# Attention scores on TensorE: the product with the keys' low parts as two 64-row products on separate row halves

## The chip, the cores and the metric

One NeuronCore of a Trainium2 chip runs the whole kernel. The metric is the device time of one execution in microseconds (us); lower is better. Of the core's engines, TensorE (PE) multiplies, VectorE (DVE), ScalarE (ACT) and GpSimd (POOL) do the element work, and SyncE (SP) issues transfers.

## What is computed

A transformer block over an image of 48 x 48 tokens with 768 channels and 12 heads of 64 channels: layer norm, attention with relative position terms, projection, layer norm, MLP. What matters here is the attention:

```python
attn = einsum('bqc,bkc->bqk', q * scale, k)        # 12 heads, 2304 x 2304 scores each
attn = softmax(attn + rel_h + rel_w)               # relative position terms, one row and one column table
out  = einsum('bqk,bkc->bqc', attn, v)
```

All inputs and the output are 32-bit floats. The kernel multiplies in a rounded 32-bit format (fp32r) that keeps fewer bits. To come near full precision it splits an operand into a high part (the rounded value) and a low part (what the rounding left over) and adds up products of parts.

## The kernel before

Five stages run one after the other: norm and q, k, v products with splitting and spilling to DRAM (`phase_qkv`, to about 465 us), attention (`phase_attention`, about 465 to 1860 us), projection and second norm (to about 2040 us), MLP (to the end).

**Tiling of the attention.** A head has 2304 queries, taken in 6 groups of 384 (`NCH = 6`, `CH = 384`); 12 heads give 72 groups (`GROUPS`). A group g has 9 steps s: 3 query tiles of 128 (`qt`) times 3 key chunks of 768 (`c`, `KEYS = 2 * CH`). So there are 648 steps. In a step TensorE does, in this order:
- scores (L787): 4 products of 384 columns into the two PSUM banks of one `score_ps` buffer, one bank for each half j of the key chunk. The stationary operand is always the same 128 x 128 tile of `queries`: its rows 0 to 63 hold the high part of the head's 64 channels of q, rows 64 to 127 the low part. The moving operand is `keys`, whose rows 0 to 63 and 64 to 127 hold the same thing: first the keys' high part (part 0), then their low part (part 1). So part 0 gives q_hi x k_hi + q_lo x k_hi, and part 1 gives q_hi x k_lo + q_lo x k_lo, each over 128 rows.
- turns (L799): 6 transposes of 128 x 128 exponentials of a group before, into `turn_ps` (3 banks).
- products with the values (L812): 4 products of 384 columns, the exponentials' high and low parts for two tiles of keys, into `out_ps`.
- in step 4 of a group also 3 small products that fold the two halves of the output (L780).

Turns and value products lag the scores by 11 and 12 steps (`earlier`). Around them, in the order of each engine's own list: POOL adds the position terms into `bias` (L753, two instructions a step), DVE adds scores and bias and takes the maximum (L836) and then computes two low parts `pT_lo` (L846), ACT copies two high parts `pT_hi` out of `turn_ps` (L886) and takes the exponential (L898). Semaphores tie them: TensorE may write `score_ps` for step n once DVE has finished step n - 2, and turns tile kt once the low part of tile kt - 3 is made.

**Loops.** `groups` writes out groups 0 to 3, loops over pairs of groups (a body of 18 steps, 34 rounds), and writes out two more for the tail. All engines use it. Where keys are addressed, TensorE works out `slot` from the loop counter, since the keys of two heads lie in two slots of `keys` (`[P, 4 * TOK]`, two slots of 2 x 2304 columns).

**Transfers.** SP loads each group's `queries` in two transfers (L578, high part to rows 0 to 63, low part to rows 64 to 127) and six of position terms (L593), and each head's `keys` in four transfers of 64 x 2304 (L687), one head ahead. The first head's keys and first groups' queries are loaded while `phase_qkv` ends (`load_first_keys`, `load_queries`).

Of the kernel before, what the change touches and what calls it, by code (L numbers as in the profile page):

```python
# [14 lines left out]
P = 128  # L15
GRID = 48
TOK = GRID * GRID
C = 768
NH = 12
# [22 lines left out]
def wait(eng, sem, value):  # L42

    if isinstance(value, int) and value <= 0:
        return
    eng.wait_ge(sem, value)
# [43 lines left out]
def phase_qkv(nc, io, con, scr, front):  # L90
# [11 lines left out]
    with ExitStack() as ctx:  # L102
# [78 lines left out]
        with nc.Block() as block:  # L181

            @block.sync
            def _(sp):
# [72 lines left out]
                for half in range(2):  # L257
                    for t in range(TT):
                        if half == 1 and t == 1:

                            sp.wait_ge(v_mm, TT)
                            for s in range(3):
                                sp.wait_ge(out[s], 16 * 24)
                            for s in range(2):
                                sp.wait_ge(g_out[s], 16 * 2 * 2 + 16)
                            load_queries(sp, scr, front, 0, 0)
                            load_terms(sp, scr, front, 0, 0)
                        if half == 1 and t in (3, 5, 7, 9):
                            load_first_keys(sp, scr, front, (t - 3) // 2)
                        if half == 1 and t == 11:  # L270
                            load_queries(sp, scr, front, 1, 0)
                            load_terms(sp, scr, front, 1, 0)
                        sp.wait_ge(v_lo, TT * half + t + 1)
                        dst = scr["v"][t * P:(t + 1) * P, half * (NH // 2):(half + 1) * (NH // 2), :, :]
                        sp.dma_start(dst, vparts[t % 3][:, :, :, :].bitcast(F32)).then_inc(v_out[t % 3], 16)
                        if t % 3:
                            store_rel(rel_round(4 + half, t // 3), t % 3 - 1)
# [296 lines left out]
def load_queries(sp, scr, front, gi, h):  # L574

    p = gi % 2
    for part in range(2):
        sp.dma_start(front["queries"][p][part * HD:(part + 1) * HD, :].bitcast(F32),  # L578
                     scr["qk"][0, part, ds(h * HD, HD), gi * CH:(gi + 1) * CH]).then_inc(front["q_in"][p], 16)


def load_terms(sp, scr, front, gi, h):
# [10 lines left out]
            sp.dma_start(front["terms"][p][:, a, j * GRID:(j + 1) * GRID], src).then_inc(front["rel_in"][p], 16)  # L593


def load_first_keys(sp, scr, front, i):

    dup, part = i // 2, i % 2
    sp.dma_start(front["keys"][dup * HD:(dup + 1) * HD, part * TOK:(part + 1) * TOK].bitcast(F32),
                 scr["qk"][1, part, 0:HD, :]).then_inc(front["k_first"], 16)  # L600


def phase_attention(nc, io, con, scr, front, nxt):
# [9 lines left out]
    with ExitStack() as ctx:  # L613
# [29 lines left out]
        def groups(eng, step):  # L643

            def group(g, p):
                for s in range(9):
                    step(g, p, s)

            for g in range(LOOP_FROM):
                group(g, g % 2)  # L650
            with eng.Fori(LOOP_FROM // 2, GROUPS // 2) as i:
                for p in range(2):
                    group(2 * i + p, p)
            for g in range(GROUPS, GROUPS + 2):
                group(g, g % 2)
# [12 lines left out]
        with nc.Block() as block:  # L668

            @block.sync  # L670
            def _(sp):
                def load_group(g, gi, h):
                    if isinstance(g, int) and g >= GROUPS:
                        return
                    wait(sp, scored, 9 * (g - 1))
                    wait(sp, biased, 9 * (g - 1))
                    passed(sp, sp_passed)
                    load_queries(sp, scr, front, gi, h)
                    load_terms(sp, scr, front, gi, h)

                def load_keys(h):
                    wait(sp, scored, 9 * NCH * (h - 1))
                    passed(sp, sp_passed)
                    slot = (h % 2) * 2 * TOK
                    for dup in range(2):
                        for part in range(2):
                            sp.dma_start(keys[dup * HD:(dup + 1) * HD, ds(slot + part * TOK, TOK)].bitcast(F32),  # L687
                                         scr["qk"][1, part, ds(h * HD, HD), :]).then_inc(k_in, 16)

                def load_values(h, j):  # L690

                    wait(sp, multiplied, TT * (NCH * h - 1) + 6 * (j + 1) if not isinstance(h, int) or h else 0)
                    passed(sp, sp_passed)
                    src = scr["v"][j * 6 * P:(j + 1) * 6 * P, ds(h, 1), :, :].rearrange("(t p) h a d -> p (t h) (a d)", p=P)
                    sp.dma_start(values[:, j * 6:(j + 1) * 6, :].bitcast(F32), src).then_inc(v_in[j], 16)

                def store(g, gi, h):
                    if none(g):
                        return
                    sp.wait_ge(normed, g + 1)  # L700
                    passed(sp, sp_passed)
                    dst = scr["o"][gi * CH:(gi + 1) * CH, ds(h * HD, HD)].rearrange("(a p) c -> p a c", p=P)
                    sp.dma_start(dst, o[gi % 2][:, :, :]).then_inc(o_out[gi % 2], 16)

                def head(h, more=True):
                    for gi in range(NCH):
                        g = NCH * h + gi
                        if not (isinstance(g, int) and g == 0):
                            load_group(g + 1, (gi + 1) % NCH, h + (gi + 1) // NCH)
                        store(g - 2, (gi - 2) % NCH, h + (gi - 2) // NCH)  # L710
                        later = not (isinstance(h, int) and h == 0)
                        if gi == 0 and later:
                            load_values(h, 0)
                            load_values(h, 1)
                        if gi == 1 and later:
                            load_values(h, 2)
                        if gi == 1 and more:
                            load_keys(h + 1)

                for j in range(3):  # L720
                    load_values(0, j)
                sp.dma_start(w_raw[:, :], io["w_proj"].rearrange("p k c -> p (k c)"))\
                    .then_inc(nxt["w_in"], 16)
                head(0)
                with sp.Fori(1, NH - 1) as h:
                    head(h)
                head(NH - 1, more=False)

                for s in range(2):
                    sp.wait_ge(o_out[s], 16 * (GROUPS // 2 - 1))  # L730
                sp.wait_ge(added, 9 * GROUPS)
                for t in range(2):
                    sp.dma_start(nxt["o"][t][:, :], scr["o"][t * P:(t + 1) * P, :]).then_inc(nxt["o_in"][t], 16)
                store(GROUPS - 2, NCH - 2, NH - 1)
                store(GROUPS - 1, NCH - 1, NH - 1)
                for s in range(2):
                    sp.wait_ge(o_out[s], 16 * GROUPS // 2)
# [21 lines left out]

            @block.tensor  # L760
            def _(pe):
                def step(g, p, s):
                    n, qt, c = 9 * g + s, s // 3, s % 3
                    bank = score_ps[(p + s) % 2]
                    if s == 0 and not none(g):
                        pe.wait_ge(q_in[p], 32 * (g // 2) + 32)
                        wait(pe, k_in, 64 * (g // NCH))
                    if isinstance(g, int) and g == 0 and s == 0:
                        pe.wait_ge(front["k_first"], 64)
                    if not none(g):  # L770
# [10 lines left out]
                                             oT[p][:, t * P:(t + 1) * P], con["fold"][:, :], start=True, stop=True)  # L781
                        last.then_inc(folded, 1)
                    if not none(g):
                        slot = ((g // NCH) % 2) * 2 * TOK
                        for part in range(2):
                            for j in range(2):
                                last = pe.matmul(bank[:, j, 0:CH], qg[p][:, qt * P:(qt + 1) * P],  # L787
                                                 keys[:, ds(slot + (part * TOK + c * KEYS + j * CH), CH)],
                                                 start=(part == 0), stop=(part == 1))
                        last.then_inc(scored, 1)  # L790
                    turn = earlier(g, p, s, 11)
                    if turn:
                        g2, p2, u = turn
# [9 lines left out]
                    if product:  # L803
                        g2, p2, u = product
                        if u % 3 == 0:
                            pe.wait_ge(v_in[u // 3], 16 * (g2 // NCH) + 16)
                        if u == 0:
                            wait(pe, oT_done, g2)
                        for kt in (2 * u, 2 * u + 1):
# [3 lines left out]
                                                 start=(kt == 0 and q == 0), stop=(kt == TT - 1 and q == 1))  # L813
                            last.then_inc(multiplied, 1)

                groups(pe, step)

            @block.vector
            def _(v):
# [566 lines left out]
def build(nc, io, out):  # L1386
    with ExitStack() as ctx:
        n = Names(nc, ctx)

        def dram(name, shape):  # L1390
# [19 lines left out]
        keys, small = n.sb("keys", [P, 4 * TOK], F32R), n.sb("queries", [P, 3, CH], F32R)  # L1410
        front = {
            "keys": keys, "queries": [small[:, i, :] for i in range(2)],
            "terms": [n.sb(f"rel{i}", [P, 3, 2 * GRID]) for i in range(2)],
            "q_in": [n.sem(f"at_q_in{i}") for i in range(2)], "rel_in": [n.sem(f"at_rel_in{i}") for i in range(2)],
            "k_first": n.sem("at_k_first"),
# [79 lines left out]
```

## Time and profile before

| what | us |
|---|---|
| median of 3 runs (lowest, highest) | 2936.22 (2934.45, 2940.63) |
| the profiled execution: its span, first to last instruction | 2933.5 |
| TensorE busy in the span | 2851.2 (97%) |
| VectorE busy | 1957.9 (67%) |
| ScalarE busy | 1566.9 (53%) |
| GpSimd busy | 1235.5 (42%) |

The span is one execution taken by the hardware profiler, and lies 2.7 us under the median of the runs. Busy time is that of instructions that do work on the engine. TensorE's instructions are pipelined: each is recorded for longer than the time until the next one may start, so the spacing of starts tells what one costs in a stream, and the recorded length tells how long after its start its result is there.

### The profile page before, as it was taken

The numbers are of one execution on the slowest core, as the hardware profiler recorded it, in microseconds if no ns is written. First come the engines' busy times: TensorE is split into PE (matmuls) and PEld (weight loads), VectorE is DVE, ScalarE is ACT, GpSimd is POOL, SyncE is SP. The second block draws the span as 40 slices with busy tenths as digits, with TensorE's granted clock in tenths as the row PEclk, the third lists the DMA queues.
The fourth block names the chain that finished last, engine by engine and source line by source line (L and its number), as shares of the span: only waits on it lengthen the run. The fifth ranks groups of instructions, "written<-read, shape, count | busy, mean of one in ns | idle before, by whom it ended". The sixth has DMA issues, their size and how long they took to land. (4 is left out here: it accounts for less than half of the span.)

```text
span 2933.5 us, 61870 instructions
## 1 busy us (share of the span) xinstructions
PE 2851.2 (97%) x18036; PEld 2806.7 (96%) x18036; DVE 1957.9 (67%) x4320; ACT 1566.9 (53%) x3444; POOL 1235.5 (42%) x1467
## 2 busy tenths in 40 slices
PE   5999998999999999999999999898999999999999
PEld 5999997999999999999999999798999999999999
DVE  7632325999999999999999999676434444443443
ACT  4333325888888888888888888533111111111110
POOL 3200005777777777777777777363000001000000
PEclk9999999999999999999999999999999999999999
DMA  5468785132131231231321310496210115210101
GB/s 163 157 195 249 242 237 165 24 73 61 34 70 35 60 72 32 60 72 23 72 62 32 70 35 23 135 301 226 86 47 33 48 48 198 75 48 32 48 17 49
DMA packets 259261, 272.07 MB, mean 93 GB/s; under 512 B 98240, under 2 KB 228800, under 8 KB 256000
## 3 DMA queue, kind: packets, MB, share of 16 engines
q1 hardware_dynamic: 249872, 229.99, 27.2%
q0 software_dynamic: 9328, 41.29, 4.5%
q8 instruction: 35, 0.57, 0.1%
q14 instruction: 26, 0.21, 0.0%
HBM read 172.36 MB, written 98.87 MB: 92 GB/s over the span
## 5 line engine op out<-in xcount | busy, mean ns | idle before, releaser
L753 POOL TENSOR_TENSOR pr_o<-rel 128x384 f32<-128x384 f32 x864 | 707.7, 840 | 238.1 <-DVE max L836 207.8
L886 ACT ACTIVATE pT_hi<-turn_ps 128x384 fp32r<-128x384 f32 x1296 | 566.0, 489 | 189.9 <-PE turn_ps L799 189.9
L846 DVE TENSOR_TENSOR pT_lo<-turn_ps,pT_hi 128x384 fp32r<-128x384 f32 x1296 | 659.1, 550 | 4.0 <-ACT pT_hi L886 2.9
L898 ACT ACTIVATE probs<-probs,negmax 128x768 f32<-128x768 f32 x648 | 608.3, 939 | 8.7 <-DVE negmax L850 8.7
L787 PE MATMUL score_ps<-keys,queries 128*128 (+1 forms) x2592 | 571.3, 341 | 11.8 <-PEq L181 6.7
L799 PE MATMUL turn_ps<-ident,probs 128*128 128x128 f32 x3888 | 531.6, 272 | 3.0 <-DVE pT_lo L846 2.8
L799 PEld LDWEIGHTS turn_ps<-ident,probs 128*128 128x128 f32 x3888 | 463.7, 140 | 27.6 <-DVE pT_lo L846 5.4
L812 PE MATMUL out_ps<-pT_hi,values 128*128 128x384 f32 x1296 | 489.5, 378 | 0.1
L787 PEld LDWEIGHTS score_ps<-keys,queries 128*128 128x128 f32 x2592 | 460.7, 189 | 15.5 <-issue 7.9
L836 DVE CUSTOM_DVE_ANT_0 probs<-score_ps,pr_o 128x768 f32<-128x768 f32 x432 | 411.4, 952 | 92.6 <-POOL pr_o L753 51.4
L812 PE MATMUL out_ps<-pT_lo,values 128*128 128x384 f32 x1296 | 435.2, 336 | 0.0
L753 POOL TENSOR_TENSOR bias<-rel 128x384 f32<-128x384 f32 x432 | 353.9, 840 | 103.2 <-DVE max L836 103.2
L1342 ACT ACTIVATE pr_o<-ml_h_ps,ml_b 128x384 f32<-128x384 f32 x96 | 55.7, 582 | 498.6 <-PE ml_h_ps L1160 498.6
L1263 POOL COPY ml_b<-mlp_b 128x3 f32<-128x3 f32 x16 | 5.5, 346 | 676.4 <-ACT pr_o L1342 663.7
L812 PEld LDWEIGHTS out_ps<-pT_lo,values 128*128 128x128 f32 x1296 | 246.1, 190 | 0.0
L812 PEld LDWEIGHTS out_ps<-pT_hi,values 128*128 128x128 f32 x1296 | 244.8, 189 | 0.5 <-DVE pT_lo L846 0.4
L346 PE MATMUL qkv_ps<-xT_hi,keys 128*128 (+1 forms) x864 | 234.3, 343 | 1.4 <-POOL keys L295 1.4
L1364 DVE TENSOR_TENSOR ml_acc<-ml_acc,ml_o_ps 128x384 f32<-128x384 f32 x192 | 106.4, 554 | 193.2 <-PE ml_o_ps L1310 193.2
L1375 DVE CAST ml_h_hi<-pr_o 128x384 fp32r<-128x384 f32 x144 | 52.2, 363 | 271.9 <-ACT pr_o L1342 271.9
L836 DVE CUSTOM_DVE_ANT_0 probs<-score_ps,bias 128x768 f32<-128x768 f32 x216 | 206.2, 954 | 25.3 <-PE score_ps L787 12.1
L1160 PE MATMUL ml_h_ps<-ml_xT,keys 128*128 128x384 f32 x864 | 155.8, 337 | 7.8 <-ACT pr_o L1342 7.8
L346 PEld LDWEIGHTS qkv_ps<-xT_hi,keys 128*128 128x128 f32 x864 | 161.0, 192 | 2.0 <-POOL keys L295 1.8
(142 smaller groups left out, 4823.3 us busy)
## 6 DMA issues: line engine op xcount, KB each, us to landing
qk_parts<-qkv_parts SPq DMA_DIRECT2D x72, 384.0 KB, 2.7
keys<-qk_parts SPq DMA_DIRECT2D x48, 576.0 KB, 8.8
ml_raw<-in_w_up SPq DMA_DIRECT2D x16, 1152.0 KB, 6.1
ml_raw<-in_w_down SPq DMA_DIRECT2D x16, 1152.0 KB, 5.4
rel_q<-qk_parts POOLq DMA_DIRECT2D x48, 288.0 KB, 4.8
v_parts<-qkv_parts SPq DMA_DIRECT2D x36, 384.0 KB, 3.8
queries<-qk_parts SPq DMA_DIRECT2D x144, 96.0 KB, 2.4
values<-v_parts SPq DMA_DIRECT2D x36, 384.0 KB, 3.5
```

Of the source, the lines that this page charges most:

```text
L346: last = pe.matmul(ps[oc][:, 0:CH], wt[:, w0:w0 + P], xt[:, k, ds(ch * CH, CH)], start=(k == 0 and q == 0), stop=(k == KC - 1 and q == 2))
L753: last = pool.tensor_tensor(bias[c][:, half * CH:(half + 1) * CH].rearrange("p (a h w) -> p a h w", h=BH, w=BW), rows, cols, ALU.add)
L787: last = pe.matmul(bank[:, j, 0:CH], qg[p][:, qt * P:(qt + 1) * P], keys[:, ds(slot + (part * TOK + c * KEYS + j * CH), CH)], start=(part ...
L799: last = pe.transpose(turn_ps[kt % 3][:, t * P:(t + 1) * P], probs[3 * p2 + t][:, kt * P:(kt + 1) * P], con["ident"][:, :])
L812: last = pe.matmul(out_ps[:, 0:CH], values[:, kt, :], part[kt % 6][:, :], start=(kt == 0 and q == 0), stop=(kt == TT - 1 and q == 1))
L836: v.tensor_tensor_reduce(out=probs[tile][:, c * KEYS:(c + 1) * KEYS].rearrange("p (a b) -> p a b", b=CH), in0=bank[:, :, 0:CH], in1=bias[c ...
L846: v.tensor_tensor(pT_lo[kt % 6][:, :], turn_ps[kt % 3][:, 0:CH], pT_hi[kt % 6][:, :].bitcast(F32), ALU.subtract).then_inc(lo_done, 1)
L886: act.activation(pT_hi[kt % 6][:, :], turn_ps[kt % 3][:, 0:CH], ACT.Copy).then_inc(hi_done, 1)
L898: act.activation(at, at, ACT.Exp, bias=nmax[tile][:, 0:1], accum_out=sums[p2][:, qt, c:c + 1]).then_inc(exped, 1)
L1160: last = pe.matmul(bank[:, 0:CH], w[:, w0:w0 + P], xT[:, part, k, :], start=(k == 0 and q == 0), stop=(k == KC - 1 and q == 2))
L1342: act.activation(y[f][:, :], h_ps[f][:, 0:CH], ACT.Gelu, bias=b1[(j // 3) % 2][:, f:f + 1]).then_inc(gelu, 1)
L1364: v.tensor_tensor(at, at, o_ps[r % 3][:, 0:CH], ALU.add).then_inc(added, 1)
```

## The change

The high parts of the keys are multiplied as before: two products over 128 rows, one for each PSUM bank. The low parts are multiplied with the high part of q alone, over 64 rows. The product for bank 0 uses rows 0 to 63 of `queries` and of `keys`; that for bank 1 uses rows 64 to 127 of `keys`, and a second copy of q's high part, `high_again`, which lies in rows 64 to 127 of a part of `keys` that is no longer used. The product of low with low parts is left out. For this the low keys are laid out anew: of each chunk of 768, the first 384 go to rows 0 to 63 and the second 384 to rows 64 to 127, so the two transfers of low keys carry half as much. Each group has one more transfer, for `high_again`. TensorE no longer uses `groups`: it writes out the 12 groups of two heads as one loop body (12 groups written out, 5 rounds of a body of 12 groups, two tail groups), so that the slot of the keys is a constant in the code. The other engines keep their loops.

```diff
@@ load_queries
     p = gi % 2
-    for part in range(2):
-        sp.dma_start(front["queries"][p][part * HD:(part + 1) * HD, :].bitcast(F32),
-                     scr["qk"][0, part, ds(h * HD, HD), gi * CH:(gi + 1) * CH]).then_inc(front["q_in"][p], 16)
+    both = front["queries"][p]
+    for to, part in ((both[0:HD, :], 0), (both[HD:P, :], 1), (front["high_again"][p], 0)):
+        sp.dma_start(to.bitcast(F32), scr["qk"][0, part, ds(h * HD, HD), gi * CH:(gi + 1) * CH])\
+            .then_inc(front["q_in"][p], 16)
@@ keys: load_key_part, for the first head and in load_keys for the others
-                    for dup in range(2):
-                        for part in range(2):
-                            sp.dma_start(keys[dup * HD:(dup + 1) * HD, ds(slot + part * TOK, TOK)].bitcast(F32),
-                                         scr["qk"][1, part, ds(h * HD, HD), :]).then_inc(k_in, 16)
+    half, part = i // 2, i % 2
+    to = front["keys"][half * HD:(half + 1) * HD, :]
+    src = scr["qk"][1, part, ds(h * HD, HD), :]
+    if part == 0:
+        sp.dma_start(to[:, ds(slot, TOK)].bitcast(F32), src).then_inc(sem, 16)
+    else:
+        sp.dma_start(to[:, ds(slot + TOK, TOK // 2)].bitcast(F32).rearrange("p (c t) -> p c t", t=CH),
+                     src.rearrange("p (c j t) -> p j c t", j=2, t=CH)[:, half, :, :]).then_inc(sem, 16)
@@ TensorE, scores of a step
-                        slot = ((g // NCH) % 2) * 2 * TOK
-                        for part in range(2):
-                            for j in range(2):
-                                last = pe.matmul(bank[:, j, 0:CH], qg[p][:, qt * P:(qt + 1) * P],
-                                                 keys[:, ds(slot + (part * TOK + c * KEYS + j * CH), CH)],
-                                                 start=(part == 0), stop=(part == 1))
-                        last.then_inc(scored, 1)
+                def scores(bank, p, qt, c, slot):
+                    at = slice(qt * P, (qt + 1) * P)
+                    for j in range(2):
+                        pe.matmul(bank[:, j, 0:CH], qg[p][:, at],
+                                  keys[:, slot + c * KEYS + j * CH:slot + c * KEYS + (j + 1) * CH],
+                                  start=True, stop=False)
+                    low = slice(slot + TOK + c * CH, slot + TOK + (c + 1) * CH)
+                    for j in range(2):
+                        half = slice(j * HD, (j + 1) * HD)
+                        high = qg[p][half, at] if j == 0 else front["high_again"][p][:, at]
+                        last = pe.matmul(bank[:, j, 0:CH], high, keys[half, low],
+                                         start=False, stop=True)
+                    return last
@@ TensorE, loops
-                groups(pe, step)
+                def pair_of_heads(first, head, count):
+                    for i in range(count):
+                        for s in range(9):
+                            step(first + i, i % 2, s, i, head)
+
+                pair_of_heads(0, 0, 2 * NCH)
+                with pe.Fori(1, NH // 2) as pair:
+                    pair_of_heads(2 * NCH * pair, 2 * pair, 2 * NCH)
+                pair_of_heads(GROUPS, NH, 2)
@@ build
+        "high_again": [keys[HD:P, 3 * TOK // 2 + i * CH:3 * TOK // 2 + (i + 1) * CH] for i in range(2)],
```

## Rows read from the trace of the kernel before

**Rows 1.** Busy time by stretch and engine, columns named in the second line.

```profile
core 0: us, PE busy (x) PEld busy (x) DVE busy (x) ACT busy (x) POOL busy (x), PEclk, DMA share, GB/s
540.00:1740.00 1200.00, 1200.00 (x8251) 1180.87 (x8251) 1105.64 (x2689) 1028.18 (x2314) 920.93 (x1125) 1.00 0.23 52
...
2040.00:2933.00 893.00, 890.15 (x5127) 889.83 (x5126) 369.88 (x663) 150.00 (x231) 15.94 (x29) 1.00 0.19 66
```

**Rows 2.** Timeline of one step, TensorE and its neighbours on VectorE: start, length, what.

```profile
1003.10 1.02 DVE L846 TENSOR_TENSOR pT_lo<-turn_ps,pT_hi 128x384 fp32r<-128x384 f32 x2
1003.19 0.88 PE L787 MATMUL score_ps<-keys,queries 128*128 x4
...
1003.91 0.81 PE L799 MATMUL turn_ps<-ident,probs 128*128 128x128 f32 x6
...
1004.29 0.96 DVE L836 CUSTOM_DVE_ANT_0 probs<-score_ps,pr_o 128x768 f32<-128x768 f32 x1
...
1004.46 0.19 PEld L812 LDWEIGHTS out_ps<-pT_hi,values 128*128 128x128 f32 x1
1004.48 0.42 PE L812 MATMUL out_ps<-pT_hi,values 128*128 128x384 f32 x1
1004.57 0.19 PEld L812 LDWEIGHTS out_ps<-pT_lo,values 128*128 128x128 f32 x1
...
1004.74 0.34 PE L812 MATMUL out_ps<-pT_lo,values 128*128 128x384 f32 x1
...
1004.91 0.34 PE L812 MATMUL out_ps<-pT_hi,values 128*128 128x384 f32 x1
...
1005.26 0.78 PE L780 MATMUL score_ps<-fold,oT 128*128 128x64 f32 x6
```

**Rows 3.** The same timeline, the fold of the next group, one period later.

```profile
1024.46 0.78 PE L780 MATMUL score_ps<-fold,oT 128*128 128x64 f32 x6
```

**Rows 4.** Chain that ended last, in order of time: TensorE in the MLP.

```profile
2059.67 6.24 PE ml_h_ps L1160 x36
```

**Rows 5.** Timeline of VectorE in step 4 of a group and after it.

```profile
1200.83 0.28 DVE L857 TENSOR_TENSOR o<-score_ps,rinv 128x128 f32<-128x128 f32 x1
...
1201.29 0.95 DVE L836 CUSTOM_DVE_ANT_0 probs<-score_ps,bias 128x768 f32<-128x768 f32 x1
...
1202.16 1.02 DVE L846 TENSOR_TENSOR pT_lo<-turn_ps,pT_hi 128x384 fp32r<-128x384 f32 x2
1203.10 0.15 DVE L850 TENSOR_REDUCE negmax<-max 128x1 f32<-128x3 f32 x1
1203.16 0.17 DVE L867 RECIPROCAL rinv<-total 128x3 f32<-128x3 f32 x1
1203.24 0.93 DVE L836 CUSTOM_DVE_ANT_0 probs<-score_ps,pr_o 128x768 f32<-128x768 f32 x1
```

**Rows 6.** Waits over the whole span: us in total, times, longest.

```profile
ACT pT_hi L886 <- PE turn_ps L799: 189.9, 573, 0.8
...
PE score_ps L787 <- PEq L181: 6.7, 1, 6.7
...
PE pr_o_ps L1039 <- PEq L668: 3.1, 1, 3.1
PE score_ps L787 <- DVE max L836: 5.0, 8, 0.7
```

**Rows 7.** The page's groups: the matmuls of the scores.

```profile
L787 PE MATMUL score_ps<-keys,queries 128*128 (+1 forms) x2592 | 571.3, 341 | 11.8 <-PEq L181 6.7
```

**Rows 8.** Timeline of TensorE in the first group, where only scores are computed.

```profile
473.20 0.96 PE L787 MATMUL score_ps<-keys,queries 128*128 128x384 f32 x4 [0.62 <-DVE max L836]
474.80 0.98 PE L787 MATMUL score_ps<-keys,queries 128*128 128x384 f32 x4 [0.64 <-DVE max L836]
```

**Rows 9.** SP: its transfers of queries (ns min/median/max of an issue), and its waits.

```profile
L578 SPq DMA_DIRECT2D queries<-qk_parts x114: 475/502/536, 612.1 to 1688.0; - x114
...
SPq L52 <- DVE o L859: 515.3, 72, 18.7
...
SPq L52 <- PE score_ps L787: 249.3, 58, 8.6
```

**Rows 10.** DMA issues on the page: KB each, median us from issue to landing.

```profile
keys<-qk_parts SPq DMA_DIRECT2D x48, 576.0 KB, 8.8
...
queries<-qk_parts SPq DMA_DIRECT2D x144, 96.0 KB, 2.4
```

More of the change, by code:

```diff
@@ L268, in _ @@
                         if half == 1 and t in (3, 5, 7, 9):
[L269 removed]
+                            load_key_part(sp, scr, front, 0, 0, (t - 3) // 2, front["k_first"])
                         if half == 1 and t == 11:
@@ L593, in load_terms, with load_key_part @@
             sp.dma_start(front["terms"][p][:, a, j * GRID:(j + 1) * GRID], src).then_inc(front["rel_in"][p], 16)
[L596 to L600, printed above, removed]
+def load_key_part(sp, scr, front, slot, h, i, sem):
+    half, part = i // 2, i % 2
[6 more added lines that the diff above has]
+                     src.rearrange("p (c j t) -> p j c t", j=2, t=CH)[:, half, :, :]).then_inc(sem, 16)
 def phase_attention(nc, io, con, scr, front, nxt):
@@ L684, in load_keys @@
                     slot = (h % 2) * 2 * TOK
-                    for dup in range(2):
-                        for part in range(2):
-                            sp.dma_start(keys[dup * HD:(dup + 1) * HD, ds(slot + part * TOK, TOK)].bitcast(F32),
-                                         scr["qk"][1, part, ds(h * HD, HD), :]).then_inc(k_in, 16)
+                    for i in range(4):
+                        load_key_part(sp, scr, front, slot, h, i, k_in)
                 def load_values(h, j):
@@ L761, in _, with step @@
             def _(pe):
-                def step(g, p, s):
+                def scores(bank, p, qt, c, slot):
[11 more added lines that the diff above has]
+                    return last
+                def step(g, p, s, i, head):
                     n, qt, c = 9 * g + s, s // 3, s % 3
@@ L765, in step @@
                     if s == 0 and not none(g):
-                        pe.wait_ge(q_in[p], 32 * (g // 2) + 32)
-                        wait(pe, k_in, 64 * (g // NCH))
+                        pe.wait_ge(q_in[p], 48 * (g // 2) + 48)
+                        wait(pe, k_in, 64 * (head + i // NCH))
                     if isinstance(g, int) and g == 0 and s == 0:
@@ L783, in step @@
                     if not none(g):
-                        slot = ((g // NCH) % 2) * 2 * TOK
-                        for part in range(2):
-                            for j in range(2):
-                                last = pe.matmul(bank[:, j, 0:CH], qg[p][:, qt * P:(qt + 1) * P],
-                                                 keys[:, ds(slot + (part * TOK + c * KEYS + j * CH), CH)],
-                                                 start=(part == 0), stop=(part == 1))
-                        last.then_inc(scored, 1)
+                        scores(bank, p, qt, c, (i // NCH % 2) * 2 * TOK).then_inc(scored, 1)
                     turn = earlier(g, p, s, 11)
@@ L805, in step @@
                         if u % 3 == 0:
-                            pe.wait_ge(v_in[u // 3], 16 * (g2 // NCH) + 16)
+                            back = -((s - 12) // 9)
+                            pe.wait_ge(v_in[u // 3], 16 * (head + (i - back) // NCH) + 16)
                         if u == 0:
```

## The prediction

> **What bounds the kernel now.** I read the busy time by stretch first. From 540 to 1740 us, the steady part of the attention, TensorE is busy for 1200.00 of 1200.00 us at the full granted clock, VectorE for 1105.64, ScalarE for 1028.18, GpSimd for 920.93 [rows 1]. So TensorE sets the pace and VectorE is close behind it. Busy is not yet bound, so next the waits: ScalarE waits for TensorE's turns 573 times, 189.9 us in all, while TensorE's score products wait for VectorE 8 times, 5.0 us in all [rows 6], all near the start, where only scores are computed and a step takes 1.60 us (473.20 to 474.80) [rows 8]. Then the timeline of one step [rows 2]: scores from 1003.19 to 1003.91 (0.72 us for 4), turns to 1004.48 (0.57 for 6), value products to 1005.26 (0.78 for 4), in all 2.07 us. The fold of the next group starts 19.20 us after this one's (1005.26 to 1024.46) [rows 2, 3], so a group of 9 steps takes 19.2 us. Removed TensorE time shortens the attention one for one, as long as nothing else takes over.
>
> What one product of 384 columns costs in a stream is read where nothing else lies between: 36 in 6.24 us, 0.173 us each [rows 4]. Its recorded length is 341 ns [rows 7], so its result is there about 0.168 us (0.341 - 0.173) after the next product may start.
>
> **What is removed.** Two of the 4 score products of a step, each 128 rows by 384 columns: 2 x 0.173 = 0.346 us. There are 648 steps (2592 / 4 [rows 7]); the first 9 are not paced by TensorE [rows 8], which leaves 639.
>
> **What is added in their place.** Two products of 64 rows by 384 columns, on different row halves and into different banks. They stream as many columns each as the old ones, so the saving hangs wholly on their running at the same time. No instruction of the trace uses a part of the rows, so I bound the pair. Lower end: the second is hidden under the first, 0.173 us, and 0.173 is saved. Upper end of the pair itself: one after the other, 0.346, nothing saved. The operands lie in disjoint rows and the results in disjoint banks, so nothing they use is shared; I take the overlap, and price what comes with it.
>
> **The handovers.** A step now changes from 128-row to 64-row products and back, each time with other weights. The nearest rows are handovers between kinds of TensorE work. From scores to turns there is no visible cost (4 products in 0.72 us, 0.69 by the stream price). From turns to value products there is one: the first value product holds the second back to 0.26 us after its own start (1004.48 to 1004.74) against 0.17 for the next (to 1004.91), so 0.085 us; its weight load starts only at 1004.46 and the next load follows 0.11 us later, which is what a load costs when nothing hides it [rows 2]. So one handover lies between 0 and 0.085 us by these rows, and up to 0.168 us if all work in flight has to finish before the rows are regrouped. I take the middle of the two rows, 0.0425 each, 0.085 for both: the two weight loads of the pair (2 x 0.11) have one product of 0.173 to hide under, so a little must show, but nothing in the rows stalls for a result in flight. Net saving of a step 0.173 - 0.085 = 0.088 us, and 639 x 0.088 = 56.2 us. The ends: 639 x 0.173 = 110.5 us saved, and 639 x (0.336 - 0.173) = 104.2 us lost.
>
> The Trainium skill, TensorEngine Tiling (Array Packing), Key Properties, speaks against the change: tiles work independently, but going from one tiling mode to another "drains the TensorE". No row here shows such a change of mode; with the drain the sum would end at the far end just named, not at my value.
>
> **The loop.** TensorE's body grows from 18 to 108 steps. The price of one jump back to the start of a body is not visible in the trace where the body is small: in the MLP, whose body of 6 units holds 648 products, TensorE is busy for 890.15 of 893.00 us [rows 1]. The new body holds 12 x 132 = 1584 products and as many weight loads. If its start is no longer at hand when it jumps back, the engine waits for instructions. The nearest rows are the two waits for TensorE's own sequencer on entering a stage, 3.1 and 6.7 us [rows 6]. Five rounds have 4 jumps: 0 to 26.8 us, and I take the smaller wait, since only the jump itself is in question: 4 x 3.1 = 12.4 us. Code in a straight line costs nothing visible: the 4 groups written out today run at TensorE's pace.
>
> The Trainium skill, Runtime: NRT & Kernel Launch, Instruction fetch mechanics, says that TensorE holds 2048 instructions, and that a taken branch out of the held blocks must fetch first. An estimate from it: the new body's 3168 do not fit, the MLP's 1296 do. The trace agrees as to the MLP, and a stall per jump is in the sum above.
>
> **Edits at no cost.** One more transfer of queries for each group: its issue takes 0.502 us of SP, which waits 515.3 and 249.3 us for others [rows 9]. Behind it in SP's list are the position terms, the stores, values and keys; a group's loads are issued when the group two before it is scored, 19.2 us ahead of use, against 2.4 us to landing [rows 10]. TensorE's wait for 48 instead of 32 counts ends with the last of three transfers, still inside that cover; without the cover each group would lose up to 2.4 us. The keys' low parts move half as many bytes in shorter runs; they are asked for most of a head ahead (some 90 us), and land in 8.8 us [rows 10]. Constant addresses take register work off TensorE's sequencer, which holds nothing up now. Semaphores are raised by the last product as before.
>
> **What is late next.** VectorE. Its own work in a step: L836 to L846 0.87 us (1201.29 to 1202.16), two low parts 0.94 (to 1203.10), and with the maximum and the reciprocal 1.95 (to 1203.24); once in a group the output scaling adds 0.46 (1200.83 to 1201.29) [rows 5]. A group: 9 x 1.81 + 3 x 0.06 + 0.08 + 0.46 = 17.0 us, against TensorE's 19.2 now, 18.4 in my forecast and 17.6 at the best end. TensorE stays last in all of them. The second three turns of a step, at about 1004.20 (1003.91 + 0.29), need the first low part of the step before, made by about 1003.61 (1003.10 + 0.51) [rows 2]: some 0.5 us ahead now, some 0.4 us with a step shorter by 0.088.
>
> **Sum.** 2933.5 - 56.2 + 12.4 = 2889.7 us for the span; the runs' median lies 2.7 us above the span, so 2892 us, 1.5% faster.
>
> **Rivals.**
> First, the slower one: TensorE must empty itself at each regrouping. Place: before the first 64-row product and before the first turn behind the pair. Price 0.168 us each, 639 x (0.336 - 0.173) = +104.2, +12.4 for the jumps: 3053 us; if the next weight load cannot be made ready meanwhile either, 2 x 0.11 x 639 = 141 us more, 3193. It decides as soon as a handover costs over 0.077 us ((0.173 - 12.4 / 639) / 2). For it: partial sums of a 128-row product pass through the rows that the next one wants to use apart. Against it: TensorE changes its kind of work twice a step today at no more than 0.085.
> Second, no gain: the change does not do what it says. Either the pair runs one after the other, or the handovers cost the full 0.085 each and eat the saving (0.003 x 639 = 2 us). Both end near 2936 + 12 = 2948 us, less if the jumps are free. For it: both products read their stream from the same memory through one engine, and today no two products overlap.
> Third, VectorE takes the bound: it starts 0.22 us after the scores end (1003.19 + 0.88 = 1004.07, to 1004.29 [rows 2]), and if this lag cannot be hidden by TensorE's running ahead, a group can't fall under about 17.0 + 9 x 0.2 = 18.8 us, a gain of 0.4 x 71 = 28 us less 12: 2920 us. Against it: there are two score buffers, and TensorE waits 8 times only.
>
> **Chances.** Forecast with its neighbours (2830 to 2928) 0.46, first rival 0.29, second 0.18, third 0.07. Range: it must reach from the full saving nearly to the drained case, 2835 to 3060; what is left out is the best end and the drained case with exposed loads, about 0.15. The forecast's own range is 2830 to 2928. About 0.2% (6 us) is what a measurement can tell from no change. Faster by more: the forecast and most of the third rival, 0.51. Same: a part of the second (free jumps), and of the third, 0.10. Slower: the first and the larger part of the second, 0.39.
>
> **What the profile after would show.** The two 64-row products' starts a few tens of ns apart if they overlap, 0.17 if not. The time from the first score product to the first turn: 0.54 us at best, 0.58 to 0.65 by my forecast, about 0.70 if nothing is gained, 0.87 if drained. Folds 18.4 us apart instead of 19.2. Four gaps of TensorE with its sequencer as releaser, one every 12 groups. VectorE's share of the steady stretch up from 92% to about 96%. Wrong would be: a longer score section, waits of TensorE for VectorE or for queries, or a change outside 465 to 1860 us.

## The result and the profile after

The changed kernel takes 3067.89 us (median of 4 runs, 3061.92 to 3070.46) against 2935.34 us (median of 4): 1.0446 times as long, 95% interval 1.0432 to 1.0459. It is slower by 132.6 us; I had forecast 44 us less, and the time lies 8 us above the upper end of my range, 3060. Its profiled span is 3067.8 us, 134.3 us more.

The busy time by stretch, with the columns of [rows 1], shows that TensorE still sets the pace, VectorE's share falls from 92% to 85%, and the MLP is as before (889.50 of 892 us). So the loss lies in the attention.

```profile
core 0: us, PE busy (x) PEld busy (x) DVE busy (x) ACT busy (x) POOL busy (x), PEclk, DMA share, GB/s
540.00:1740.00 1200.00, 1189.55 (x7509) 959.25 (x7508) 1017.13 (x2448) 936.56 (x2105) 837.76 (x1024) 0.99 0.21 49
...
2175.00:3067.00 892.00, 889.50 (x5124) 889.18 (x5123) 368.95 (x661) 149.92 (x231) 14.96 (x28) 1.00 0.19 66
```

The timeline of one step answers to [rows 2]: start, length, what.

```profile
1004.18 0.52 PE L769 MATMUL score_ps<-keys,queries 128*128 128x384 f32 x2
...
1004.63 0.18 PEld L776 LDWEIGHTS score_ps<-keys,queries 64*128 64x128 f32 x1 [0.26 <-issue]
1004.63 0.44 PE L776 MATMUL score_ps<-keys,queries 64*128 64x384 f32 x1
1004.63 0.18 PEld L776 LDWEIGHTS score_ps<-keys 64*128 64x128 f32 x1
1004.63 0.44 PE L776 MATMUL score_ps<-keys 64*128 64x384 f32 x1
...
1005.01 0.87 PE L811 MATMUL turn_ps<-ident,probs 128*128 128x128 f32 x6
...
1005.63 0.42 PE L825 MATMUL out_ps<-pT_hi,values 128*128 128x384 f32 x1
...
1006.41 0.51 PE L769 MATMUL score_ps<-keys,queries 128*128 128x384 f32 x2
```

The second of the two 128-row products, by itself:

```profile
1004.36 0.34 PE L769 MATMUL score_ps<-keys,queries 128*128 128x384 f32 x1
```

The two 64-row products start in the same hundredth of a microsecond: they do overlap. Yet the scores take 0.83 us (1004.18 to 1005.01) where four products took 0.72, the turns 0.62 (before: 0.57), the value products 0.78 as before; the step 2.23 instead of 2.07. Read by starts: the pair starts 0.27 us after the second 128-row product (0.268 in the median of the steps), where a stream has 0.173, so the pair waits 0.095 us. Its record is 0.44 us long instead of 0.34: its weight load starts with it and is not hidden, 0.105 (a further pair behind it would start after 0.278, as an experiment below shows). The turns start 0.37 us after the pair (1004.63 to 1005.01, 0.371 in the median): 0.105 for the load, 0.173 for the stream, and 0.093 of waiting once more. The turns themselves are 0.057 us longer in the median, which I put down to their own first load. Together 0.35 us of handovers for 0.173 saved.

The second part stands in TensorE's timeline at each of the four jumps back to the start of the new loop body (here between the second and the third pair of heads):

```profile
958.07 0.34 PE L825 MATMUL out_ps<-pT_lo,values 128*128 128x384 f32 x1
961.03 0.61 PE L769 MATMUL score_ps<-keys,queries 128*128 128x384 f32 x2 [2.63 <-issue]
...
962.95 0.52 PE L825 MATMUL out_ps<-pT_lo,values 128*128 128x384 f32 x1
963.27 0.52 PE L825 MATMUL out_ps<-pT_hi,values 128*128 128x384 f32 x1
```

TensorE stands still for 2.6 us and then goes on at the lower clock: value products every 0.32 us instead of 0.17.

The sum: folds are 20.77 us apart instead of 19.20, so a step costs 1.57 / 9 = 0.174 us more, and the 639 steps that TensorE paces 111 us. Four of the periods are 25.16, 25.37, 26.39 and 24.94 us long, 18.8 us over four of 20.77. That is 130 of the 134.3 us. Of the rest, 1.8 us are a later start of the attention (467.55 against 465.76); over the kept traces this start lies anywhere from 461.0 to 467.6 us, also where nothing ahead of it differs, so it isn't shown to come from the change. 2.5 us lie behind the last fold.

### The profile page after: what moved, and what is told of

The parts are those of the page before. It is cut to its first block and busy times, and to the rows that moved or that the text cites. A ratio compares the mean times of both kernels' runs of the same rounds, so it can differ in the third digit from the quotient of the medians.

```text
span 3067.8 us, 60743 instructions
## 1 busy us (share of the span) xinstructions
PE 2977.0 (97%) x18036; PEld 2663.1 (87%) x18036; DVE 1971.6 (64%) x4320; ACT 1568.7 (51%) x3444; POOL 1235.1 (40%) x1467
## 5 line engine op out<-in xcount | busy, mean ns | idle before, releaser
L811 PE MATMUL turn_ps<-ident,probs 128*128 128x128 f32 x3888 | 571.2, 283 | 2.2 <-DVE pT_lo L867 2.0
L811 PEld LDWEIGHTS turn_ps<-ident,probs 128*128 128x128 f32 x3888 | 415.3, 141 | 125.0 <-DVE pT_lo L867 70.1
L769 PE MATMUL score_ps<-keys,queries 128*128 128x384 f32 x1296 | 350.2, 351 | 17.6 <-issue 10.4
L776 PE MATMUL score_ps<-keys,queries 64*128 64x384 f32 x648 | 289.9, 447 | 0.0
L776 PE MATMUL score_ps<-keys 64*128 64x384 f32 x648 | 288.7, 446 | 0.0
L776 PEld LDWEIGHTS score_ps<-keys,queries 64*128 64x128 f32 x648 | 120.0, 185 | 169.7 <-issue 169.7
L769 PEld LDWEIGHTS score_ps<-keys,queries 128*128 128x128 f32 x1296 | 234.3, 192 | 22.6 <-issue 19.6
```

The source lines that it names most:

```text
L769: pe.matmul(bank[:, j, 0:CH], qg[p][:, at], keys[:, slot + c * KEYS + j * CH:slot + c * KEYS + (j + 1) * CH], start=True, stop=False)
L776: last = pe.matmul(bank[:, j, 0:CH], high, keys[half, low], start=False, stop=True)
L811: last = pe.transpose(turn_ps[kt % 3][:, t * P:(t + 1) * P], probs[3 * p2 + t][:, kt * P:(kt + 1) * P], con["ident"][:, :])
```

## The experiments

My theory after the result: a step pays for going over to 64 rows and back, a fixed price for each return trip, and the long loop body costs some 5 us at each jump. Rivals: the price belongs to every 64-row product with its weights; to new weights as such, with no change in rows; or to what stands beside the pair. Times below are against the kernel before on the same chip.

In the diffs, `...` stands for lines that are left out.

**The loop alone.** The kernel before with TensorE's new loop and its constant key slot, four 128-row products:

```diff
...
-                groups(pe, step)
+                pair_of_heads(0, 0, 2 * NCH)
+                with pe.Fori(1, NH // 2) as pair:
+                    pair_of_heads(2 * NCH * pair, 2 * pair, 2 * NCH)
+                pair_of_heads(GROUPS, NH, 2)
```

> The kernel before with TensorE's new loop alone (12 groups written out, constant key slot), the four 128-row score products kept. My theory, from the trace of the changed kernel: folds are 20.77 us apart everywhere but at the four jumps back, where they are 24.9 to 26.4 us apart, so the loop costs 4.39 + 4.60 + 5.62 + 4.17 = 18.8 us; expected 2936 + 19 = 2955 us, groups of 19.2 us, four odd gaps. Rival: the gaps belong to the pair (or to the transfer of the second copy of the queries), and the new loop is free: 2936 us.

2952.92 against 2936.86 us, ratio 1.0058 (1.0042 to 1.0075): 16.1 us. Groups are 19.20 us, but four are 23.98, 23.96, 22.10 and 23.68, together 16.9 us more. The gap and the clock in this kernel, first in the timeline, then by stretch (columns as above; the eighth number behind the span's length is the granted clock):

```profile
922.56 0.96 PE L787 MATMUL score_ps<-keys,queries 128*128 128x384 f32 x4 [2.91 <-issue]
```

```profile
917.00:922.60 5.60, 2.69 (x19) 2.34 (x17) 3.33 (x9) 3.19 (x8) 3.44 (x5) 1.00 0.19 47
922.60:926.00 3.40, 3.40 (x15) 3.37 (x16) 2.08 (x4) 1.60 (x3) 1.22 (x2) 0.62 0.18 34
926.00:930.00 4.00, 4.00 (x27) 3.93 (x26) 2.44 (x5) 2.40 (x7) 2.00 (x3) 0.90 0.00 0
```

After 2.9 us of standing still the granted clock is 0.62 on average over the next 3.4 us, for the most part its 1.2 GHz level; the two steps behind the gap take 3.29 and 2.52 us instead of 2.07. So 2.9 us of this jump are the stop and 1.7 us the clock.

**The pair with short bodies.** The changed kernel, its loop split into bodies of two groups, one for each slot of keys:

```diff
...
+                with pe.Fori(1, NH // 2) as pair:
+                    for second in range(2):
+                        with pe.Fori(0, NCH // 2) as i:
+                            for p in range(2):
+                                group(2 * NCH * pair + NCH * second + 2 * i + p, p, second * 2 * TOK)
...
```

> The changed kernel with shorter loop bodies on TensorE (two groups each, one body for each slot of the keys, so that addresses stay constant); the products are those of the changed kernel. My theory: the jumps' 18.8 us go away, the pair's price stays: 3068 - 19 = 3049 us, groups of 20.77 us. Rival (the gaps at the jumps are not due to the long body): 3068 us.

3046.78 us, ratio 1.0376 (1.0359 to 1.0394): 109.9 us for the pair alone, groups of 20.77 us, no gaps. So the pair's price is 1.57 / 9 = 0.174 us net for each step; with the 0.173 saved, a return trip costs 0.347 us.

**A body between the two.** The kernel before with 6 groups in TensorE's body:

```diff
...
+                with pe.Fori(1, NH) as i:
+                    for p in range(NCH):
+                        group(NCH * i + p, p % 2)
...
```

> The kernel before with TensorE's body at 6 groups instead of 2 (6 written out, 11 rounds of 6): 792 products and as many weight loads in the body, half of the new loop's. My theory: what costs at the jump is that the body's start is no longer held, and a body of this size, near that of the MLP's 648 products, is still held: no gaps, 2936 us. Rival (a jump costs more the longer the body, or whatever its size above the old): 10 jumps of about 4.7 us, 2983 us.

The expectation fell: 2986.56 against 2935.6 us, ratio 1.0177 (1.0162 to 1.0191). All ten jumps have their gap, 5.2 us each in the group periods (23.76 to 25.17 instead of 19.20). The instruction queue between 600 and 1600 us, in this kernel:

```profile
q8 instruction: 75, 1.23, 0.5%
```

and in the kernel with the new loop alone:

```profile
q8 instruction: 66, 1.08, 0.5%
```

The kernel before moves none on this queue in that stretch. 75 packets in 1000 us are 9.0 for each round of 120.4 us (6 x 19.2 and the 5.2 of a jump), 148 KB by 1.23 MB / 75; the new body's 66 are 15.5 for a round of 234.6 us, some 254 KB. So a body is fetched anew in each round in both. The packets come in whole pieces, so their sum is more than the body; the trace of this kernel holds 1900 instructions of TensorE for one round, since my count of products and weight loads alone (792 + 792) had left out its waits and register instructions. A part of the mechanism stands: each jump back to a body that is fetched anew has its stop, and the kernel before, whose body is not, has none in its 33 jumps. What fell is my guess at the size. It lies between the MLP's body of 648 products and as many loads, which is held (some 1350 instructions in a round, and no packet on this queue from 2240 to 2800 us), and this one. A jump isn't cheaper for the shorter body: 5.2 us here, 4.2 on average with the body of 12 groups.

**What the saving would be worth.** The kernel before with the second bank's q x k_lo left out, three 128-row products in a step:

```diff
-                        for part in range(2):
-                            for j in range(2):
+                        for part, j in ((0, 0), (0, 1), (1, 0)):
...
```

> The kernel before with the low product for the second bank left out: three 128-row products in each step, no 64-row ones. It is what the change would give if going over to 64 rows and back cost nothing. My theory (TensorE alone sets the pace, each product 0.173 us): groups of 19.2 - 9 x 0.173 = 17.64 us, 2936 - 639 x 0.173 = 2826 us. Rival (VectorE or the chain through it takes over): groups of 18.0 us or more, 2850 us or more.

2847.14 us, ratio 0.9699 (0.9682 to 0.9715): 89.7 us less, where I expected 110. Groups are 17.8 and 18.1 us in turn, not 17.64. VectorE, in the step behind the fold:

```profile
1010.90 0.95 DVE L835 CUSTOM_DVE_ANT_0 probs<-score_ps,bias 128x768 f32<-128x768 f32 x1
...
1012.86 0.93 DVE L835 CUSTOM_DVE_ANT_0 probs<-score_ps,pr_o 128x768 f32<-128x768 f32 x1
```

Its step takes 1.96 us there, with the reciprocal in it, above TensorE's 1.90, and TensorE's turns stretch from 0.57 to 0.67 and 0.63 us until VectorE has caught up. So TensorE sets the pace in most steps and VectorE in a few, although its sum for a group (17.0 us by [rows 5]) is below.

**Both low products left out** (two products in a step, q x k_lo left out altogether):

```diff
-                        for part in range(2):
-                            for j in range(2):
+                        for j in range(2):
...
```

> The kernel before with both low products left out: two 128-row products in each step. TensorE's own need falls to 19.2 - 3.1 = 16.1 us for a group, below the 17.0 us that I worked out for VectorE. My theory: VectorE sets the pace at 17.0 to 17.3 us for a group, about 2936 - 71 x 2.05 = 2790 us, and TensorE shows waits for VectorE. Rival (TensorE still sets the pace): 16.1 us, 2715 us.

2800.24 us, ratio 0.9541 (0.9525 to 0.9556), groups of 17.28 us, and TensorE waits for VectorE (from 600 to 1600 us):

```profile
PEld turn_ps L798 <- DVE pT_lo L845: 45.1, 144, 0.5
```

VectorE is next in line, at 17.3 us for a group.

**One of the pair.** The kernel with short bodies, without the product on rows 64 to 127 (the second bank lacks its low part):

```diff
-                    for j in range(2):
-                        half = slice(j * HD, (j + 1) * HD)
-                        high = qg[p][half, at] if j == 0 else front["high_again"][p][:, at]
-                        last = pe.matmul(bank[:, j, 0:CH], high, keys[half, low],
-                                         start=False, stop=True)
+                    last = pe.matmul(bank[:, 0, 0:CH], qg[p][0:HD, at], keys[0:HD, low], start=False, stop=True)
```

> The kernel of e2 with only the first of the two 64-row products (rows 0 to 63, bank 0); the second bank gets no low product. My theory: the two run at the same time and what costs is going over to 64 rows and back, so leaving one out changes nothing: as e2, groups of 20.77 us. Rival (each 64-row product costs its own weight load or its own stream): groups shorter by 9 x 0.10 to 9 x 0.17, 19.2 to 19.9 us.

3040.73 against 2933.21 us, ratio 1.0367 (1.035 to 1.0385), groups of 20.73 us against 20.77. The second product with its load costs 0.004 us a step; the whole price stays with one 64-row product.

**Both on the same rows** (both products use rows 0 to 63, so the second bank gets the first's low part and its own is left out):

```diff
-                        half = slice(j * HD, (j + 1) * HD)
-                        high = qg[p][half, at] if j == 0 else front["high_again"][p][:, at]
-                        last = pe.matmul(bank[:, j, 0:CH], high, keys[half, low],
+                        last = pe.matmul(bank[:, j, 0:CH], qg[p][0:HD, at], keys[0:HD, low],
```

> The kernel of e2 with both 64-row products on rows 0 to 63 (the second with the wrong operands). My theory: they can't overlap, the handovers stay: one stream of 0.173 more for each step, groups of 20.77 + 9 x 0.173 = 22.3 us, about e2 + 111 us. If the second also shows its weight load, 22.3 to 23.2 us. Rival (the row half doesn't matter): as e2.

3154.19 us, ratio 1.0751 (1.0733 to 1.0769), groups of 22.27 us, 0.167 us more for a step than with the pair on two halves: one stream, its weight load hidden. The overlap needs the separate halves.

**The pair twice** (the low part added twice):

```diff
-                    for j in range(2):
+                    for time, j in ((0, 0), (0, 1), (1, 0), (1, 1)):
...
```

> The kernel of e2 with the 64-row pair issued twice in each step (the low part is added twice). My theory: the price of a handover is fixed, a further pair costs its stream alone: e2 + 639 x 0.173 = e2 + 111 us, groups of 22.3 us. Rival (the price hangs on every 64-row product, with its weight load and emptying): e2 + 639 x 0.3 or more, groups of 23.5 us or more.

3156.57 us, ratio 1.0759 (1.0741 to 1.0777), groups of 22.30 us. The timeline of its scores:

```profile
1004.44 0.52 PE L769 MATMUL score_ps<-keys,queries 128*128 128x384 f32 x2
...
1004.89 0.44 PE L776 MATMUL score_ps<-keys,queries 64*128 64x384 f32 x1
...
1005.17 0.34 PE L776 MATMUL score_ps<-keys,queries 64*128 64x384 f32 x1
...
1005.44 0.87 PE L811 MATMUL turn_ps<-ident,probs 128*128 128x128 f32 x6
```

A further pair costs (22.30 - 20.77) / 9 = 0.17 us, its stream, with loads hidden: its record is 0.34 long again. The first pair's exposed load (0.28 to the second) and the wait before the turns (0.27 behind the second) are there once each. The price belongs to the trip.

**Other weights, no 64 rows.** The kernel before, each low product with another tile of queries:

```diff
-                                last = pe.matmul(bank[:, j, 0:CH], qg[p][:, qt * P:(qt + 1) * P],
+                                tile = (qt + part + part * j) % 3
+                                last = pe.matmul(bank[:, j, 0:CH], qg[p][:, tile * P:(tile + 1) * P],
```

> The kernel before, four 128-row products, but each of the two low ones with another tile of queries as stationary operand, so that three different sets of weights are used in a step and never 64 rows. My theory: the handovers' price is that of changing the number of rows, not of changing weights: 2936 us, groups of 19.2 us. Rival (new weights are what costs 0.1 us each): up to 9 x 0.2 = 1.8 us for a group more, 3050 us.

2933.52 against 2933.21 us, ratio 1.0001 (0.9991 to 1.001), groups of 19.20 us. New weights cost nothing within the scores while the number of rows stays.

**One trip for two steps.** The kernel with short bodies; at even steps the low pair of the next step follows that of this one:

```diff
...
+                        if even:
+                            high(bank, p, qt, c, slot, True)
+                            low(bank, p, qt, c, slot, False).then_inc(scored, 1)
...
+                            wait(pe, added, n)
+                            low(score_ps[(p2 + s2) % 2], p2, s2 // 3, s2 % 3, slot, True)
+                        else:
+                            high(bank, p, qt, c, slot, False).then_inc(scored, 1)
...
```

> The kernel of e2, but TensorE goes over to 64 rows only once in two steps: at an even step it issues the high products and the low pair of this step and then the low pair of the next step (into its free buffer, as the first of that sum), at an odd step the high products alone. All products of e2 are there; for the odd groups the fold is one step later. My theory: each handover pair costs a fixed 0.36 us, whatever stands between, and a pair of 64-row products 0.173. A group is then 19.2 - 9 x 0.173 + 4.5 x 0.36 = 19.26 us, and the kernel about 2937 us, level with the one before. Rival (the price hangs on each pair of 64-row products): as e2, groups of 20.77 us, 3047 us. Second rival (two steps ahead is too much for the score buffers): TensorE waits for VectorE, groups between the two.

2937.98 against 2935.89 us, ratio 1.0007 (0.9998 to 1.0016); the folds are 21.2 and 17.2 us apart in turn, 19.2 on average. Half as many trips give back all of the 110 us: 9 x 0.173 saved and 4.5 x 0.347 paid for each group come to nothing, as measured. In its timeline the trip stands once (1004.25 to 1004.80 for two pairs), and the next step goes without:

```profile
1003.79 0.52 PE L768 MATMUL score_ps<-keys,queries 128*128 128x384 f32 x2
1004.25 0.44 PE L778 MATMUL score_ps<-keys,queries 64*128 64x384 f32 x1
...
1004.80 0.88 PE L823 MATMUL turn_ps<-ident,probs 128*128 128x128 f32 x6
...
1006.21 0.52 PE L768 MATMUL score_ps<-keys,queries 128*128 128x384 f32 x2
1006.57 0.81 PE L823 MATMUL turn_ps<-ident,probs 128*128 128x128 f32 x6
```

**The pair first.** The kernel with short bodies, the low pair ahead of the high products:

```diff
...
+                        pe.matmul(bank[:, j, 0:CH], high, keys[half, low], start=True, stop=False)
+                    for j in range(2):
+                        last = pe.matmul(bank[:, j, 0:CH], qg[p][:, at],
+                                         keys[:, slot + c * KEYS + j * CH:slot + c * KEYS + (j + 1) * CH],
+                                         start=False, stop=True)
```

> The kernel of e2 with the 64-row pair ahead of the two 128-row products of a step, so that the handovers are from the value products to the pair and from the pair to the high products; the turns follow 128-row products. My theory: the price is that of going over and back, and hardly depends on the neighbours: two waits of 0.105 us, the pair's weight load of 0.105 and part of the next load (0.05 to 0.105): groups of 20.7 to 21.3 us, e2 plus 0 to 35 us. Rival (the price comes from the turns behind the pair, another data format): shorter groups, 19.9 to 20.3 us.

3068.61 against 2935.89 us, ratio 1.0453 (1.0437 to 1.0469), groups of 21.08 us: 0.034 us more for a step than behind the high products. Its timeline:

```profile
1004.77 0.34 PE L823 MATMUL out_ps<-pT_lo,values 128*128 128x384 f32 x1
1005.04 0.44 PE L772 MATMUL score_ps<-keys,queries 64*128 64x384 f32 x1
...
1005.41 0.62 PE L774 MATMUL score_ps<-keys,queries 128*128 128x384 f32 x2
```

0.27 from the last value product to the pair and 0.37 from the pair to the first high product, as at the other place: the turns are not what makes it dear. Behind the pair now follows a 384-column product, whose load shows 0.105 us (its successor starts after 0.279 instead of 0.173), and the turns are back at 0.57: hence the 0.034 more.

**Batches ahead of the value products.** The kernel of the batches with both low pairs moved behind the turns:

```diff
-                            low(bank, p, qt, c, slot, False).then_inc(scored, 1)
...
                     turn = earlier(g, p, s, 11)
...
+                    if not none(g) and even:
+                        low(bank, p, qt, c, slot, False).then_inc(scored, 1)
...
```

> The kernel of e9 with the two low pairs of a batch moved from behind the high products to behind the turns, ahead of the value products; those show a weight load of 0.085 us already. My theory: the two waits of 0.105 us and the pair's load stay, the load of the first turn (0.05) is hidden again, and the load of the first value product is shown once instead of twice, so a handover pair costs 0.33 instead of 0.36 us: 324 x 0.03 = 10 us less than e9, about 2928 us. Rival (the scores of the even steps come 0.57 us later, and VectorE loses more than that gives): e9 or slower, up to 324 x 0.3 = 97 us more.

My expectation fell and the rival held, beyond the 97 us that I had given it: 3077.51 against 2935.6 us, ratio 1.0487 (1.0472 to 1.0502), some 140 us more than the batches behind the high products. The folds are 23.3 and 19.1 us apart in turn. VectorE waits for the late scores and TensorE then for VectorE, in the timeline:

```profile
1004.12 0.55 PE L817 MATMUL turn_ps<-ident,probs 128*128 128x128 f32 x3 [0.39 <-DVE pT_lo L883]
...
1005.26 0.96 DVE L873 CUSTOM_DVE_ANT_0 probs<-score_ps,pr_o 128x768 f32<-128x768 f32 x1 [0.73 <-PE score_ps L778]
```

No version tried with all of q_hi x k_lo came out ahead of the kernel before; the batches of two are level with it. Batches of more than two pairs were not tried.

## Why the prediction was wrong

- **What bounds the kernel**: held. With TensorE's work cut (three products) the time falls, with nothing else touched.
- **The overlap of the pair**: held. Starts 0.00 to 0.01 us apart; one of the pair costs as much as both, and on the same rows a stream more.
- **The handovers**: this step failed. I put 0.0425 us on each, 0.085 for both, from the middle of two handovers that the trace of before shows. Measured is 0.347 for both. Neither row was a change in rows: scores to turns and turns to value products change operands while all 128 rows stay in use. The run with other weights shows that new weights alone cost nothing; what the 0.085 at the value products is was not tested. Each change in rows waits 0.09 to 0.10 us and shows the next weight load. With 0.347 in place of 0.085 the pair's term turns from 56 us saved to 639 x 0.174 = 111 us lost; measured, 109.9.
- **The first rival**, a drain at each change in rows, to which I gave 0.29, is the one that the runs bear out in place and in price. By the rule that I cited from the Trainium skill (TensorEngine Tiling (Array Packing), Key Properties: changing the tiling mode drains TensorE) the trace agrees: each of the 648 pairs starts at least 0.268 us after the product before it, where a stream has 0.173. That TensorE waits until work in flight has ended is not shown. By the records the pair starts 0.07 us before the product ahead of it ends (1004.36 + 0.34 against 1004.63), and the profile's ends of products are modelled, so the recorded length, from which I took my price, can't settle it. I had weighed that sentence lower than two rows that were about something else. My price for the rival, 0.168 us a side and no exposed load, comes near the sum by luck (0.336 against 0.347), with the parts wrong: 0.095 and 0.093 of waiting, and 0.105 and 0.057 of weight loads that are not done ahead. Its time, 3053 us, is short of the measured one by 15 us, 7 of them this price and 6 the jumps.
- **The jumps**: right in kind, too small. I took 3.1 us for each, the smaller wait for the sequencer in [rows 6]; measured 4.0 to 4.7 (16.1 / 4 alone, 18.8 / 4 with the pair). The stop itself is 2.4 to 2.9 us in these two kernels; what I left out is that the clock falls behind it.
- **What is late next**: I had VectorE at 17.0 us for a group and TensorE last down to 17.6. The run with three products shows 17.8 and 18.1: VectorE's steps at and behind the fold make it late, and sums over a group hide that. This step missed by some 20 us at the best end, though it played no part at the measured one.
- **Edits at no cost**: held within 2 us. The kernel with short bodies has all of them, and its excess of 109.9 us is met by the steps alone (639 x 0.174 = 111).
- **The range** ended at 3060: it took in the drain but not the drain with the jumps as they are.
- **The signs**: the four gaps and the starts of the pair came as named (the timeline puts the gaps down to issue, not to the sequencer's own wait). The longer score section, which I had named as a sign of being wrong, came too. Its 0.83 us lie next to the 0.87 of the drained case. VectorE's share fell to 85% instead of rising to 96%, since the group grew.

## What to carry to other kernels

An operation that needs another division of TensorE's rows is paid by the trip, not by the product: here 0.35 us for going to 64 rows and back, against 0.173 us saved by each overlapped pair of 384 columns, so two pairs in one trip break even, and by this sum only longer runs could win, which no run here tried. Where the trace of before has no row for a step, a row about another kind of step is no bound: its neighbour's price should not pull the estimate away from a stated rule that is about this very step. And a loop body written out for constant addresses has to be priced at each of its jumps, with the clock that the stop costs.

## What the runs showed of the hardware

- Two 64-row products on separate halves and banks start together and cost one stream; on the same half, 0.167 us more.
- A change in rows: 0.09 to 0.10 us of waiting each way, and the first weight load behind it is not hidden (0.105 before a 384-column product, some 0.06 before a turn). Three sets of weights in a row without such a change: 1.0001 of the time.
- A body of 1900 instructions is fetched anew in each round (9.0 packets of 16 KB), as the longer one is (15.5); one of some 1350 is held. Each jump back to a body that is fetched anew stops TensorE for 2.4 to 3.4 us, and at the jump worked out above the lower clock behind it costs 1.7 us more. By the rule of the Trainium skill (Runtime: NRT & Kernel Launch, Instruction fetch mechanics) a taken branch out of the held blocks must fetch first, and the traces agree. By that page TensorE holds 2048 instructions; the body of 1900 is below that and was fetched anew all the same, so for the size the measurement decides.
